# The MoE FFN of an attention block taken by halves of the sequences

### What is the reference?

```python
x = x + xattn(layernorm(x), ctx_1024, Wq, bq, Wk, bk, Wv, bv, Wo, bo)
x = x + ffn(layernorm(x), gate_w, w1, w2, w3)

def ffn(x, gate_w, w1, w2, w3):      # x: 64 x 64 x 128
    probs = softmax(x @ gate_w.T)                      # 8 experts
    mask = one_hot(top_k(probs, 2))                    # by token and choice
    count = cumsum(mask over the tokens and choices of a sequence)
    keep = mask * (count <= 20)
    combine = (probs * keep)[..., None] * one_hot(place)   # b s e c
    dispatch = einsum('bsm,bsec->ebcm', x, combine != 0)
    h1 = einsum('ebcm,emh->ebch', dispatch, w1)        # 128 to 448
    h3 = einsum('ebcm,emh->ebch', dispatch, w3)
    expert_out = einsum('ebch,ehm->ebcm', silu(h1) * h3, w2)
    return einsum('ebcm,bsec->bsm', expert_out, combine)

```

### What does the change do?

The FFN's tiles are taken in 12 visits of experts: experts 0 to 3 with the first half of the sequences, 4 to 7 with both halves, then 0 to 3 with the second half. The first half is routed in attention steps 24 to 29 and gathered behind the last steps. LN2 of the last macro tile, the routing and the gathering of the second half, the weighed one-hots of all, and the combination of the first four macro tiles stand in the loop over tiles. A gather's product is split by the sequence (64 rows, 160 columns), with the slots of one sequence to ScalarE and of the other to VectorE. The products up have four PSUM banks in place of seven, the slots' outputs lie over the slots, and x1 over x. GpSimd takes three of the four low parts of a tile from VectorE. The weights are split in the attention loop, stored to DRAM in both parts, and loaded back for the visits from the fourth on. All LN1 statistics stand ahead of the attention loop. All loops are unrolled.

```diff
+VISITS = ([(e, (0, 1)) for e in range(4)] + [(e, (0, 1, 2, 3)) for e in range(4, EXPERTS)]
+          + [(e, (2, 3)) for e in range(4)])
+FTILES = [(n, e, part) for n, (e, parts) in enumerate(VISITS) for part in parts]
...
+        def gathered(t):
+            return {STEPS + 1: range(0, 4), STEPS + 2: range(4, 10), STEPS + 3: range(10, 16)}.get(t, range(0))
+        def gathered_beside(i, k):
+            n = 16 + 4 * (i - 6) + k - 2
+            return n if 16 <= n < TILES else None
+        def slot_bank(n):
+            return 5 if n >= 16 else 2 * (n % 2)
+        def summed_beside(i):
+            return i - 25 if 25 <= i < 29 else None
...
+            def load_weights(n):
+                if n == 3:
+                    sp.wait_ge(s_kept, 16 * EXPERTS)
+                sp.wait_ge(s_dn, FIRST[n - 2])
+                sp.dma_start(w_parts[:, (n + 2) % 3, :, :].rearrange("p h c -> p (h c)").bitcast(F32), w_kept[VISITS[n][0]]
+                             ).then_inc(s_w[(n + 2) % 3], 16)
...
+            def weights_low(n):
+                pool.wait_ge(s_whi, n + 1)
+                g.tensor_tensor(w_parts[:, n % 3, 1, :], w_raw[:, :], w_parts[:, n % 3, 0, :].bitcast(F32),
+                                ALU.subtract).then_inc(s_wlo, 1)
...
+            def low_part(i, c):
+                pool.wait_ge(s_ghi, i * CHUNKS + c + 1)
+                if c == 0:
+                    used(pool, s_dn, i - 1)
+                g.tensor_tensor(gated_lo[:, i % 2, c, :], gated[:, c, :], gated_hi[:, i % 2, c, :].bitcast(F32),
+                                ALU.subtract).then_inc(s_glo, 1)
...
+            for i in range(NT):
+                if i == 0:
+                    ln2(MACROS - 1)
+                for c in range(LAST):
+                    low_part(i, c)
+                if i == 0:
+                    h_low(MACROS - 1)
+                if 6 <= i < 6 + UNITS:
+                    weigh_places(i - 6)
...
-            for m in range(3):
+            for m in range(MACROS):
...
+            def one_hot(n):
+                wide_units = [P, 2, EXPERTS, CAP]
+                if n % 8 == 0:
+                    dve.wait_ge(s_pl, n // 8 + 1)
+                used(dve, s_g, 2 * (n - 3))
+                v.tensor_tensor(onehot[:, n % 4, :, :].rearrange("p t (e c) -> p t e c", e=EXPERTS),
+                                places[:, 2 * n:2 * n + 2, :].unsqueeze(3).to_broadcast(wide_units),
+                                cv["place"].unsqueeze(1).unsqueeze(1).to_broadcast(wide_units), ALU.is_equal
+                                ).then_inc(s_oh, 1)
...
+            def slots_copy(n):
+                dve.wait_ge(s_g, n + 1)
+                if n == 0:
+                    dve.wait_ge(s_ts, STEPS)
+                    dve.wait_ge(s_kx, MACROS)
+                v.tensor_copy(slots[:, 2 * n + 1, :, :],
+                              ps[:, slot_bank(n) + 1, 0:2 * SLOTS].rearrange("p (h s) -> p h s", h=2)
+                              ).then_inc(s_gd, 1)
...
+                if t == 29:
+                    route(0, 5)
...
+                if 24 <= t < 29:
+                    route(0, t - 24)
+                if 30 <= t < 32:
+                    one_hot(2 * (t - 30))
+                    one_hot(2 * (t - 30) + 1)
+                for n in gathered(t):
+                    slots_copy(n)
+                    if n % 2 == 1 and n // 2 + 4 < 8:
+                        one_hot(n // 2 + 4)
...
+            for i in range(NT):
+                if i == 0:
+                    ln2_stats(QUADS - 1)
+                for c in range(CHUNKS):
+                    gate_part(i, c)
+                    if c == 0 and i > 0:
+                        last_low_part(i - 1)
+                    if c == 0 and i > 0 and summed_beside(i - 1) is not None:
+                        add_experts(summed_beside(i - 1))
+                    if i == 6 and c == 0:
+                        route(1, 5)
+                        for n in range(8, 12):
+                            one_hot(n)
+                    n = gathered_beside(i, c)
+                    if n is not None:
+                        slots_copy(n)
+                        if n % 2 == 1 and n // 2 + 4 < UNITS:
+                            one_hot(n // 2 + 4)
+                    if summed_beside(i) is not None and c in (2, 3):
+                        odd_rows(summed_beside(i), 2 * c - 3)
+                if i > 0:
+                    expert_out_copy(i - 1)
+                if 6 <= i < 6 + UNITS:
+                    mark_places(i - 6)
+                if i == 2:
+                    logits_copy(MACROS - 1)
+                    route(1, 0)
+                if 3 <= i < 6:
+                    route(1, i - 2)
+                if i == 5:
+                    route(1, 4)
...
+            def gather(n):
+                bank = slot_bank(n)
+                pe.wait_ge(s_oh, n // 2 + 1)
+                pe.wait_ge(s_hlo, n // 4 + 1)
+                if n == 0:
+                    pe.wait_ge(s_mx, STEPS)
+                if n == 1:
+                    pe.wait_ge(s_exp, STEPS)
+                if n == 16:
+                    pe.wait_ge(s_x1, QUADS)
+                    pe.wait_ge(s_pl, 2)
+                ahead = 1 if n < 16 else 0
+                used(pe, s_ga, n - ahead)
+                used(pe, s_gd, n - ahead)
+                for part in range(2):
+                    for b in range(2):
+                        rows = slice(b * SEQ, (b + 1) * SEQ)
+                        ins = mm(ps[:, bank + b, part * SLOTS:(part + 1) * SLOTS],
+                                 h_parts[rows, n // 16, part, n % 16, :], onehot[rows, n // 2 % 4, n % 2, :],
+                                 start=True, stop=True)
+                ins.then_inc(s_g, 1)
...
+                if c < LAST:
+                    if c < 2:
+                        used(pe, s_gt, (i - 1) * CHUNKS + c + 3)
+                    else:
+                        pe.wait_ge(s_si, i * CHUNKS + 1)
+                    products(c % 2, c * P, s_h1)
+                    used(pe, s_gt, i * CHUNKS + 1 if c == 2 else (i - 1) * CHUNKS + 3 - c)
+                    products(2 + c % 2, (LAST + c) * P, s_h3)
+                else:
+                    pe.wait_ge(s_si, i * CHUNKS + 2)
+                    products(BOTH, 2 * LAST * P, s_h1)
...
+            for i in range(NT):
+                if i == 1:
+                    h_turn(MACROS - 1)
+                if i == 2:
+                    logits_product(MACROS - 1)
+                if i > 0 and summed_beside(i - 1) is not None:
+                    combine(summed_beside(i - 1), 3)
+                for c in range(CHUNKS):
+                    up(i, c)
+                    n = gathered_beside(i, c)
+                    if n is not None:
+                        gather(n)
+                    if summed_beside(i) is not None:
+                        turn_slots(summed_beside(i), c)
+                        if c > 0:
+                            combine(summed_beside(i), c - 1)
+                    if i == 6 and c == 0:
+                        count_chosen(1)
+                    if 7 <= i < 7 + UNITS and c == 1:
+                        turn_comb(i - 7)
+                if i > 0:
+                    down(i - 1)
+            down(NT - 1)
+            pe.wait_ge(s_eo, NT)
+            for m in range(4, MACROS + 1):
+                for j in range(4):
+                    if m < MACROS:
+                        turn_slots(m, j)
+                if m > 4:
+                    for j in range(4):
+                        combine(m - 1, j)
```

More of the change, by code:

```diff
@@ L73, in used, with build @@
         eng.wait_ge(semaphore, count)
[L76 to L107, removed]
+VISITS = ([(e, (0, 1)) for e in range(4)] + [(e, (0, 1, 2, 3)) for e in range(4, EXPERTS)]
+          + [(e, (2, 3)) for e in range(4)])
+FTILES = [(n, e, part) for n, (e, parts) in enumerate(VISITS) for part in parts]
+FIRST = [next(i for i, tile in enumerate(FTILES) if tile[0] == n) for n in range(len(VISITS))]
+SPLIT = [3, 4, 5, 6, 7, 0, 1, 2]
+def build(nc, x, ctx_t, early, once, late, weights, out):
     with ExitStack() as stack:
@@ new lines, in build @@
+        bv_rows = place(R1, "bv_rows", [P, D])
+        R2 = region("attention_rings", HALFWAY, top[SL])
+        h_ring = place(R2, "h_ring", [P, 2, 4, D])
+        ht_ring = place(R2, "ht_ring", [P, MT])
+        logits = place(R2, "logits", [P, TILES, EXPERTS])
+        HT = TILES // 2
+        rt = [place(R2, f"route_{i}", [P, HT, EXPERTS]) for i in range(8)]
+        rs = [place(R2, f"route_s{i}", [P, HT]) for i in range(6)]
+        v_diag = place(R2, "v_diag", [P, 2, 8, 2 * GROUPS, VCOLS])
@@ new lines, in build @@
+        silu = place(G, "silu", [P, 2, PS])
+        gated = place(G, "gated", [P, CHUNKS, PS])
+        gated_hi = place(G, "gated_hi", [P, 2, CHUNKS, PS], F32R)
+        gated_lo = place(G, "gated_lo", [P, 2, CHUNKS, PS], F32R)
+        G2 = region("attention_constants", top[C], top[G])
```

(218 more changed lines are left out.)

601 lines of the change are left out of this document (285 added, 316 removed).

### Where does the old version spend its time?

The page is one execution under the profiler, slowest core; times in us unless marked ns, Lnnn a source line. Parts: engine busy times, 40 slices in busy tenths (PEclk is TensorE's granted clock), DMA queues, the critical chain, the costliest instruction groups (busy, mean ns, idle before and its releaser), DMA issues.

```text
span 447.8 us, 12036 instructions
## 1 busy us (share of the span) xinstructions
PE 390.5 (87%) x4390; PEld 338.6 (76%) x4390; DVE 315.7 (70%) x702; ACT 228.3 (51%) x493; POOL 157.5 (35%) x210
## 2 busy tenths in 40 slices
PE   2899999999999986217667999999999999998996
PEld 0478888888988875205445999999898989897996
DVE  1347768667565442489994788899998989886553
ACT  2235656655664331104555775667566675774421
POOL 3753294584661322926663004042231404000000
PEclk9999999999998685555986899999999999999999
DMA  8300000004000000130000002020201000000123
GB/s 232 92 1 27 26 4 26 27 1 155 3 4 3 1 1 1 22 108 1 0 1 0 1 1 66 0 67 2 64 1 64 0 0 0 0 0 0 35 61 95
DMA packets 12380, 13.42 MB, mean 30 GB/s; under 512 B 688, under 2 KB 9136, under 8 KB 12336
## 3 DMA queue, kind: packets, MB, share of 16 engines
q1 hardware_dynamic: 12336, 12.81, 9.3%
HBM read 10.71 MB, written 2.10 MB: 29 GB/s over the span
## 4 chain that ended last, share of the span: by engine, by line
PE 76%; DVE 11%; ACT 4%; issue 3%; POOL 2%; DMA 1%; DVEq 1%; SPq 0%; POOLq 0%; ACTq 0%
PE ps L1051 8%; PE ps L1163 6%; PE ps L1165 6%; PE ps L1164 6%; PE ps L1015 6%; PE ps L1020 5%; PE ps L1227 3%; PE ps L1217 3%; PE ps L1182 3%; PE ps L1185 3%; PE ps L1183 3%; PE ps L1069 3%; ACT probs_t L550 3%; DVE onehot L864 2%; PE ps L1190 2%
## 5 line engine op out<-in xcount | busy, mean ns | idle before, releaser
L636 ACT CAST gated_hi<-gated 128x320 fp32r<-128x320 f32 (+1 forms) x128 | 58.8, 459 | 37.2 <-DVE gated L908 33.2
L908 DVE TENSOR_TENSOR gated<-ps,silu 128x320 f32<-128x320 f32 (+1 forms) x128 | 62.8, 491 | 19.8 <-PE ps L1165 5.7
L1163 PE MATMUL ps<-slots_hi,w_lo 128*128 (+1 forms) x224 | 70.7, 315 | 0.8 <-ACT comb_t L624 0.7
L1164 PE MATMUL ps<-slots_lo,w_hi 128*128 (+1 forms) x224 | 70.1, 313 | 0.0
L1165 PE MATMUL ps<-slots_hi,w_hi 128*128 (+1 forms) x224 | 69.9, 312 | 0.0
L550 ACT ACTIVATE probs_t<-ps 128x1024 f32<-128x1024 f32 x32 | 32.8, 1024 | 55.0 <-PE ps L1024 55.0
L717 DVE TENSOR_REDUCE row_max<-ps 128x16 f32<-128x1024 f32 x32 | 39.2, 1224 | 29.5 <-PE ps L1015 29.5
L892 DVE TENSOR_TENSOR gated_lo<-gated,gated_hi 128x320 fp32r<-128x320 f32 x96 | 54.2, 564 | 1.0
L1020 PE MATMUL ps<-qx,kx 32*128 32x128 f32 x512 | 52.8, 322 | 0.0
L650 ACT ACTIVATE silu<-ps 128x320 f32<-128x320 f32 x96 | 41.9, 436 | 16.7 <-PE ps L1165 14.6
L1015 PE MATMUL ps<-kx,qx 32*128 32x128 f32 x512 | 48.8, 320 | 0.5 <-DVE maxima_t L726 0.5
(11 more groups left out here) (114 smaller groups left out, 835.7 us busy)
## 6 DMA issues: line engine op xcount, KB each, us to landing
w_raw<-in_w SPq DMA_DIRECT2D x8, 448.0 KB, 3.4
ctx_ring<-in_ctx_t SPq DMA_DIRECT2D x8, 256.0 KB, 2.8
x_all<-in_x SPq DMA_DIRECT2D x8, 256.0 KB, 6.8
w_raw<-in_w SPq DMA_DIRECT2D x8, 256.0 KB, 3.6
out<-out_ring SPq DMA_DIRECT2D x8, 256.0 KB, 2.3
once_sb<-in_once SPq DMA_DIRECT2D x1, 384.0 KB, 6.0
early_sb<-in_early SPq DMA_DIRECT2D x1, 196.0 KB, 2.5
late_sb<-in_late SPq DMA_DIRECT2D x1, 146.5 KB, 4.4
```

The source lines that it names most:

```text
L636: s.copy(gated_hi[rows, part % 2, c, :], gated[rows, c % 2, :]).then_inc(s_ghi, 1)
L908: v.tensor_tensor(gated[rows, c % 2, :], ps[rows, bank, 0:PS], silu[rows, c % 2, :], ALU.mult).then_inc(s_gt, 1)
L1163: mm(to, w13_lo[:, u, cols], hi, start=True, stop=False)
L1164: mm(to, w13_hi[:, u, cols], lo, start=False, stop=False)
```

### What were the times without the change?

| | |
|---|---|
| median of 3 runs | 445.62 us |
| profiled execution, its own time | 449.55 us |
| its span, mean granted clock | 447.8 us, 0.919 |
| TensorE matmul busy (390.5 us) | 87% |
| VectorE busy (315.7 us) | 70% |
| ScalarE busy (228.3 us) | 51% |
| GpSimd busy (157.5 us) | 35% |

### What did the forecast say?

It took VectorE to bound the one-hots, gathers and slot copies before the tiles, and TensorE the tiles and combination: 446 - 82 + 16 + 26 - 16 + 8 + 8 = 406 us, between 390 and 426.

### What happened to the run time?

The kernel now needs 8.4% more time.

The change makes the kernel slower: 484.2 us (480.8 to 487.27 in four runs) against 447.68 us (445.41 to 466.33 in four), a ratio of 1.084 with a 95% interval of 1.073 to 1.095. The profiled execution took 481.6 us, its span is 479.8 us and its mean granted clock 0.885. In some executions TensorE was granted less clock and the time grew by some per cent, so runs are given with their spread, ratios leave such executions out, and stretches are compared inside the traces.

The account below looks back on a forecast made before the run.

Parts of the forecast that it names:

- the stretch between attention and tiles: Between attention loop and first expert tile: 82 us without overlap, to be taken apart, with 16 us of gathers left open.
- the tail behind the last tile: Behind the last tile: half of the combination moves beside tiles, so 16 us leave the tail.
- the moved and added work: In attention and tiles: 26 us of moved TensorE work, 8 us for LN1 statistics and routing, 8 us of waits.
- 8 us, for LN1 statistics and routing: All LN1 statistics ahead of the attention loop, and routing steps between VectorE's maxima, add 8 us.
- The combination beside the tiles: In the expert tiles: 192 matmuls and turns of half the combination at 0.08 us each, 16 us.
- The gathers and turns beside tiles: In the tiles: 64 gather matmuls and 64 turns at 0.08 us; 8 us of waits for fewer banks and queued gathers.
- The open gathers: Between attention and tiles: sixteen gathers at VectorE's pace, 16 x 0.83 = 13 us, with 3 us of latency 16.
- the removal of the open routing and gathering: First half's routing goes into attention steps, second half's beside tiles; of 82 us, 16 us of gathers stay open.
- GpSimd keeps pace: In the tiles: GpSimd takes three low parts of a tile at about 0.8 us each and keeps pace.
- the strongest way to a slower kernel: Every tile waits, 6.7 us instead of 5.0: 54 us over 32 tiles, about 452 us; slower by over 1%: 0.03.

### Why was the prediction wrong?

The change was forecast at 406 us and faster, and took 484 us. Its gain was sized about right: the stretch between attention and tiles, from the last row maximum to the first product of a tile, fell by 56.8 us (forecast 66), and the tail behind the last tile by 15.5 (forecast 16). What the moved and added work costs in its new places was not: 103.9 us (35.1 in the attention, from its first to its last row maximum, and 68.8 in the tiles) where the forecast had 42.

- **The main cause is two places in which the new order makes TensorE wait: the cast of the weights at the head of a macro tile, and half of the combination beside tiles.** With that cast at the end of a macro tile and that half behind the tiles, the profiled span is 434.0 us in place of 479.8, 45.8 us less. Attention and tiles then take 42 us more than before in place of 103.9, and the tail is as long as before (34.3 us). The kernel took 435.65 us, 2.9% less than the one before (interval 1.8 to 4.0%): the rest of the change, taken together, is a gain.
- **In the attention the forecast had 8 us, for LN1 statistics and routing; it was 35.** The step that failed is that it left out the splitting of the weights, which the change put there too: it costed nothing of the casts, the loads and the stores. The load of the next expert starts only when GpSimd has split the last, and it is issued 0.4 us behind a store of 1.4 MB; it landed 7.2 us after its issue. ScalarE's cast, first in its macro tile, waited up to 6.0 us for it with all of the attention's work behind it, and TensorE then ran at a granted clock of 0.50. Moving the cast by three steps alone took the stretch from 172.7 to 151.3 us, with the same traffic. In the traces with the cast at the head the stretch took 172.7, 184.3 and 189.6 us, and with the cast at the end 151.3 and 151.8, so the size of the loss varies and its direction doesn't. No run put the load ahead of the store. Of the 14 us over before that are left, one macro tile with routing has 6.8 (24.3 against 17.56 us), the last one, with routing too, 3.4 (20.5 against 17.1), and each of the four macro tiles before these 0.8 (18.35 against 17.56). The LN1 statistics ahead of the loop cost next to nothing: the first maximum starts at 20.9 us, against 20.5.
- **The combination beside the tiles was costed by the pace at which the same matmuls run alone, 0.08 us each, so 16 us for half of it; it took 39.7** (60.4 us for four tiles of otherwise 5.16). The step that failed is that pace: it holds where turns run a whole macro tile ahead of the products. Beside tiles each group of products stood one chunk (one of the four parts of a tile's hidden values) behind its turns, and the copy between them stood on ScalarE or VectorE behind that chunk's own activation, its product and its rounding (silu, gate and high part). TensorE waited 0.4 to 1.05 us in three chunks of a tile, 9.7 us in all, and its granted clock in the four tiles was 0.80. With the products one chunk later the four tiles took 38.5 us at full clock. With the combination behind the tiles the kernel took 25.2 us less from the first product to the end.
- **That this move wins nothing at best was in the forecast's own terms**, 16 us out of the tail and 16 us into the tiles. The runs make it a loss even without the waits, 19 against 15.3 us.
- **The gathers and turns beside tiles, forecast at 10 us with 8 us of waits, were mis-sized too**: with the combination out of the way the tiles take 197.7 us against 169.7, 28 more. The five tiles with gathers take 42.9 us for otherwise 25.8, the twelve with turns alone 5.92 each for 5.16. Routing of the second half stands in the first of the five as well, and no run separates it from the gathers.
- **The open gathers were costed by VectorE's copies at 13 us and 3 of latency**, and the stretch came out 9 us longer than that. Its pace was TensorE's: from 200 to 220 us TensorE is busy 18.41 of 20 us at a granted clock of 0.50, and VectorE 10.55, as the gathers stand between the last attention products. This is read from the trace; no run took it away.
- **Right were the removal of the open routing and gathering, and that GpSimd keeps pace**: in all tiles VectorE waited for one of its low parts once, 0.9 us. A low part takes 871 ns on GpSimd, against 483 ns on VectorE before (medians of 96), 1.80 times. The Trainium skill gives GpSimd's streaming elementwise work as twice as slow as VectorE's, in Trainium Architecture — The Big Picture, section The five engines, in one table; the trace is near that.

The prediction named waits in every tile as the strongest way to a slower kernel, for want of banks. Tiles without fillers kept their pace, 5.16 us with four banks up; the waits came from the fillers, and from the splitting of the weights in the attention, which the forecast had not priced.

### What carries over to other kernels?

Work moved into a loop is priced by what its first instruction waits for and by what stands behind it on that engine: here a cast of 1.4 us at the head of a macro tile of four steps cost 21 us, and three steps later some 0.8 us a macro tile. In this kernel matmuls that TensorE bounds gained nothing by standing beside another stage that TensorE bounds: half of the combination took 15.3 us behind the tiles, 19 us beside them with the products two chunks behind their turns, and some 40 us with one chunk, where TensorE waits for the copy between. When a diff moves several things, list every transfer and every copy that it adds to each stage before summing the one stage it is about.

### What did the runs show of the hardware?

A wait cost more than itself. In the kernel with the change the macro tile with the 5.05 us wait of ScalarE's cast goes from this maximum to that:

```profile
77.48 1.23 DVE L727 TENSOR_REDUCE row_max<-ps 128x16 f32<-128x1024 f32 x1 [0.63 <-PE ps L1037]
...
104.52 1.22 DVE L727 TENSOR_REDUCE row_max<-ps 128x16 f32<-128x1024 f32 x1 [2.27 <-PE ps L1037]
```

It took 27.0 us where an undisturbed one took 17.6, so 5.05 us of waiting became 9.5 us, with the granted clock at 0.50 in the 5 us behind it. The wait of 6.00 us made a macro tile of 27.3 us. And the wait came in every second macro tile only (casts at 42.30, 84.61 and 130.35 us). That a macro tile made long by a wait left the next load time enough to land fits this, but no run tested it.

A low part on VectorE, a subtraction of 128x320, took 483 ns in the median of the kernel before. Twelve of its 96 took 950 to 1805 ns, and all twelve ran while GpSimd was splitting weights; the mean of all 96 is therefore 564 ns. No run separates the two.
